# The value product of a cross-attention stage in two parts for each four units, each behind the first scores of a unit

### What is the reference?

```python
xq = q.reshape(b, s, N_KV_HEADS, N_REP, HEAD_DIM)
xk = k.reshape(b, t, N_KV_HEADS, HEAD_DIM)
xv = v.reshape(b, t, N_KV_HEADS, HEAD_DIM)
scores = jnp.einsum('bsgrd,btgd->bgrst', xq, xk) / math.sqrt(HEAD_DIM)
scores = scores + mask
probs = jax.nn.softmax(scores.astype(jnp.float32), axis=-1).astype(q.dtype)
out = jnp.einsum('bgrst,btgd->bsgrd', probs, xv)
```

### What does the change do?

TensorE did part r = 0 of the value product at the end of unit j = 0, part 1 at the end of unit 1, parts 2 and 3 at the end of unit 2. Now it does parts 0 and 1 in unit 1, parts 2 and 3 in unit 2, in each directly behind the first half of the scores of the unit three ahead and before the transposes of banks 0 and 1. The other engines' programs are untouched.

```diff
+    VALUES_AT = ((), (0, 1), (2, 3), ())
...
+            def ahead_of(it, n, s, half):
+                if n + AHEAD < NB:
+                    scores(it, n + AHEAD, s, half)
+                elif it < last_it:
+                    scores(it + 1, n + AHEAD - NB, 1 - s, half)
+
             def body(it, s):
                 for n in range(NB):
                     qt, j = n // R, n % R
-                    ahead = n + AHEAD
-                    for half in range(2):
-                        if ahead < NB:
-                            scores(it, ahead, s, half)
-                        elif not (isinstance(it, int) and it == last_it):
-                            scores(it + 1, ahead - NB, 1 - s, half)
-                        if half == 0:
-                            transposes(it, n, 0)
-                            transposes(it, n, 1)
+                    prev = (it, qt - 1, s) if qt else (it - 1, QT - 1, 1 - s)
+                    none = it == 0 and qt == 0
+                    ahead_of(it, n, s, 0)
+                    if not none:
+                        for r in VALUES_AT[j]:
+                            values(*prev, r)
+                    transposes(it, n, 0)
+                    transposes(it, n, 1)
+                    ahead_of(it, n, s, 1)
                     transposes(it, n, 2)
-
-                    prev = (it, qt - 1, s) if qt else (it - 1, QT - 1, 1 - s)
-                    none = isinstance(it, int) and it == 0 and qt == 0
-                    if not none and j < 3:
-                        values(*prev, j)
-                        if j == 2:
-                            values(*prev, 3)
```

### What does the profiler show before the change?

One profiled execution on the slowest core, in us unless ns is written; L12 is line 12 of the kernel. 1 busy time (PEld: TensorE's weight loads), 2 busy tenths in 40 slices (PEclk: granted clock), 3 DMA queues, 4 the chain that ended last, 5 costly groups with the idle time before them and its releaser, 6 DMA issues. The chain is left out here.

```text
span 3185.1 us, 56836 instructions
## 1 busy us (share of the span) xinstructions
PE 2997.7 (94%) x20536; PEld 2246.0 (71%) x20536; DVE 2364.9 (74%) x5371; ACT 2091.7 (66%) x3973; POOL 475.6 (15%) x388
## 2 busy tenths in 40 slices
PE   7999999789999898799999999999999999999677
PEld 6887888656666677577777777777777777777555
DVE  6444443289999444788888888888888888888688
ACT  2111211189999310699999999999999999999222
POOL 1210121000000000121212112121212121210320
PEclk9999999899999999899999999999999999999887
DMA  5434343499998688321212122121212121210502
GB/s 177 140 119 144 99 143 106 125 227 222 225 221 209 209 254 237 74 67 34 67 34 67 42 59 54 47 64 37 67 34 67 34 67 34 67 41 21 156 1 106
DMA packets 334053, 334.03 MB, mean 105 GB/s; under 512 B 17681, under 2 KB 251857, under 8 KB 333393
## 3 DMA queue, kind: packets, MB, share of 16 engines
q1 hardware_dynamic: 333776, 330.40, 38.6%
HBM read 229.67 MB, written 100.66 MB: 104 GB/s over the span
## 5 line engine op out<-in xcount | busy, mean ns | idle before, releaser
L1202 ACT ACTIVATE d_prob<-d_prob,d_nmax 128x1608 f32<-128x1608 f32 x512 | 835.9, 1633 | 17.9 <-DVE d_nmax L1266 17.9
L1119 PE MATMUL d_T<-d_ident,d_prob 128*128 128x128 f32 x6144 | 838.1, 273 | 1.4 <-ACT d_PT L1213 0.8
L1119 PEld LDWEIGHTS d_T<-d_ident,d_prob 128*128 128x128 f32 x6144 | 733.2, 141 | 57.5 <-issue 11.9
L1213 ACT ACTIVATE d_PT<-d_T 128x512 f32<-128x512 f32 x1024 | 595.5, 593 | 150.3 <-PE d_T L1119 149.1
L1266 DVE CUSTOM_DVE_ANT_0 d_prob<-d_SC,cross_mask 128x804 f32<-128x804 f32 x512 | 508.7, 994 | 217.1 <-PE d_SC L1102 216.7
L1102 PE MATMUL d_SC<-cross_K,d_Q 128*128 128x402 f32 x2048 | 643.1, 395 | 16.0 <-DMA d_x<-x 15.1
L1266 DVE CUSTOM_DVE_ANT_0 d_prob<-d_SC,cross_mask,d_nmax 128x804 f32<-128x804 f32 x512 | 535.6, 1046 | 0.6 <-PE d_SC L1102 0.4
L1102 PEld LDWEIGHTS d_SC<-cross_K,d_Q 128*128 128x128 f32 x2048 | 309.7, 191 | 255.0 <-issue 129.5
L1141 PE MATMUL d_O<-d_PT,d_V 128*32 128x512 f32 x3072 | 408.9, 605 | 0.3 <-ACT d_PT L1219 0.3
L637 ACT ACTIVATE b_prob<-b_prob,b_nmax 128x128 f32<-128x128 f32 (+3 forms) x512 | 283.7, 555 | 136.5 <-DVE b_nmax L691 135.6
L1277 DVE COPY d_PT<-d_T 128x512 f32<-128x512 f32 x512 | 351.0, 686 | 4.8 <-PE d_T L1119 4.8
(11 more groups left out here) (177 smaller groups left out, 3974.7 us busy)
## 6 DMA issues: line engine op xcount, KB each, us to landing
cross_kraw<-in_ctxT SPq DMA_DIRECT2D x128, 201.0 KB, 3.7
a_wraw<-in_wqkvT SPq DMA_DIRECT2D x48, 512.0 KB, 6.1
qk_hi<-a_st_hi SPq DMA_DIRECT2D x64, 256.0 KB, 2.4
qk_lo<-a_st_lo SPq DMA_DIRECT2D x64, 256.0 KB, 2.3
b_Q<-qk_hi SPq DMA_DIRECT2D x64, 256.0 KB, 5.1
b_Q<-qk_lo SPq DMA_DIRECT2D x64, 256.0 KB, 6.5
b_K<-qk_hi SPq DMA_DIRECT2D x64, 256.0 KB, 7.9
b_K<-qk_lo SPq DMA_DIRECT2D x64, 256.0 KB, 8.6
```

The costliest lines, as they stand in the source:

```text
L1119: last = nc.tensor.transpose(T[:, b, c * P:(c + 1) * P], prob[:, n % RING, (4 * g + c) * P:(4 * g + c + 1) * P], ident[:, :])
L1202: nc.scalar.activation(prob[:, n % RING, :], prob[:, n % RING, :], ACT.Exp, bias=nmax[:, s, 1, n:n + 1], scale=-1.0, accum_out=rsum[:, s, ...
L1213: nc.scalar.activation(PT[:, qt % 2, 4 * g:4 * g + 4, j * P:(j + 1) * P], T[:, slot_of(use), :].rearrange("p (c t) -> p c t", t=P), ACT.Co ...
```

### What were the times without the change?

| what | value |
|---|---|
| time, median of 3 runs | 3181.34 us (3180.45 to 3185.06) |
| the profiled execution: its time, its span | 3186.83 us, 3185.1 us |
| TensorE matmul busy, whole span | 2997.7 us, 94% |
| VectorE, ScalarE busy, whole span | 2364.9 us (74%), 2091.7 us (66%) |
| stretch 1900 to 2300 us, inside stage d: TensorE, VectorE, ScalarE busy | 399.85, 347.34, 364.38 of 400 us |
| the same stretch: granted TensorE clock | 1.00 |
| 1500 to 2900 us: VectorE idle, waiting for scores (433 units) | 174.0 us |
| 1500 to 2900 us: ScalarE idle, waiting for transposes | 125.1 us |

### What was predicted before the run?

TensorE's order of work was taken to set the pace, ScalarE's chain bounding the way out. Per group 1.22 us added, less about 0.25 gained and 0.27 to 0.5 saved, taken as 0.55: 70 us, for 3251 us (3212 to 3285).

### Did it help?

Slower: a run takes 3.9% more time than it did.

The changed kernel takes 3305.77 us (median of 4 runs, 3301.95 to 3309.24) against 3181.91 us for the kernel before on the same chip: ratio 1.0388, interval 1.0370 to 1.0406. That is 123.9 us more, or 0.97 us for each of the 128 groups of four units.

The account below looks back on a forecast made before the run.

Parts of the forecast that it names:

- ScalarE's chain: From unit 2's last transposes to the way out: ScalarE's fixed order allows no start before 3.95 us, about 4.1 with signalling.
- TensorE has no gap, VectorE has a little room: Cross-attention stage: TensorE's order of work sets the pace, 128 turns per group of four units; VectorE and ScalarE have little room.
- The saved switch: One of three visits to the 32-column value tiles goes: 0.27 us saved per group, perhaps 0.5 if entering behind scores is free.
- 1.22 us added: Value parts 2 and 3 leave the stretch before the way out and are paid in unit 2 ahead of its transposes.
- 0.25 us gained on ScalarE's side: The stretch from unit 2's last transposes to the way out, 4.34 us before, shrinks to about 4.1 us.
- The rival that ScalarE's chain does not bind: ScalarE's chain shortens or does not bind; only 0.27 us times 128 counts: 3147 us; chance of over 0.2% faster 0.13.

### Why was the prediction wrong in its size?

**The direction, and ScalarE's chain: right.** A group of four units (0 to 3) ends with the way out, in which TensorE turns back the value product O of the four units before, once ScalarE has copied it to SBUF. The prediction said that the way out can't follow the last transposes of unit 2 faster than ScalarE's fixed order allows (evacuate, exponentiate, evacuate, copy O), about 4.1 us where TensorE's own work is about 3.0 us. The changed kernel shows 3.96 us, with TensorE waiting in each group. This is the main cause of the measured outcome: the 1.22 us of value parts 2 and 3 were moved out from beside a chain that did not get shorter. Letting ScalarE do the exponential of the next unit 0 ahead of the evacuation of unit 2's last transposes, with nothing else changed, took 94.5 of the 124 us away (3211.3 us); putting parts 2 and 3 back behind the last transposes of unit 2 took 104 us away (3201.7 us).

**"TensorE has no gap, VectorE has a little room": the step that failed.** The prediction weighed one chain alone, let the rest of the group run at TensorE's own speed, and so put the cost of taking part 0 out of unit 0 at nothing. From the way out to the first scores of unit 1 TensorE's work without that part is 2.43 us (measured with ScalarE's exponential and VectorE's reciprocal and product both moved), but VectorE needs 2.73 us for its reduction, reciprocal, product and first maxima, counted from the way out, before the bank for those scores is free: 2.79 to 2.88 us in the changed kernel. This term, about 0.35 us in a group, was missing. Moving the reciprocal and the product behind the maxima, on VectorE alone, gave 40.5 us back, 0.32 us in a group (3265.3 us). An engine's share of busy time (VectorE 347.34 of 400 us) says nothing of such a chain.

**The saved switch: right in sum, wrong in place.** The forecast took 0.27 to 0.5 us of saved switches off the side that sets the time. Without its waits the changed group would take about 12.49 us, an estimate from rows: 7.12 from the scores of unit 1 on, 2.43 behind the way out, and 2.94 up to the way out (0.35 us for the first four transposes, then the 2.59 us that the kernel before took from 2003.92 to 2006.51). That is 0.39 us less than the 12.88 us before. From the way out to the next unit 2's transposes, 2.43 + 7.12 is 1.01 us more than the 3.57 + 4.97 before, where 1.22 us of work came in: only 0.21 us was saved there. The rest, about 0.2 us, fell inside the stretch in which TensorE now waits for ScalarE, where it is worth nothing.

**The sum.** Forecast: 1.22 us added, 0.25 us gained on ScalarE's side, 0.27 to 0.5 us saved, 0.55 us in all, 70 us. Shown: 1.22 added, 0.38 gained, 0.2 saved, 0.35 lost to VectorE, 0.99 us in all; times 128 that is 127 us, against 124 us measured. So two terms went wrong: VectorE's wait, which was left out, and the saving, of which only half counted. The gain on ScalarE's side, 0.13 us larger than forecast, went the other way. Both reorderings together reach 3166.8 us, 0.56% below the kernel before, so waits are what the change cost. In that kernel the stretch up to the way out still takes 3.20 us, 0.26 us above TensorE's own 2.94 us; the saving of 0.39 us less these 0.26 us, times 128, is 17 us, where 16 us were measured. That the 0.56% is the switch saving and not the reorderings by themselves is read from the trace of the kernel before, where neither chain holds TensorE; no run tried them there.

The rival that ScalarE's chain does not bind, so that only the saved switch counts (3147 us), was refuted by TensorE's wait for ScalarE in every group. What is left open is a small share: with parts 0 and 1 ahead of unit 1's transposes, and parts 2 and 3 back at the end of unit 2, the kernel stayed 18.6 us above the one before. VectorE's wait and ScalarE's later start both lie in it, and they were not taken apart.

The Trainium skill's page "Perfetto Trace Analysis", section "Optimizing Scalar/DVE Operations", advises: "If Scalar/Vector aren't saturated, but are causing bubbles on other engines, breaking up instructions may allow work to be completed sooner." This case agrees in its premise: both engines have idle time (ScalarE was busy for 337.15 and VectorE for 321.51 of 400 us) and yet hold TensorE. No run here broke up an instruction; ordering whole instructions differently gave 94.5 and 40.5 us.

### What carries over to other kernels?

When work of the saturated engine is moved, ask at each place that it leaves what ran beside it: there the other engine's chain, taken from the trace by start and end, becomes the lower bound of the stretch. Do this for every place that is emptied, since the waits of separate stretches add. A saving counts only in a stretch that the saving engine itself sets. Before giving such an order up, look at whether the chain has a link that may go earlier or later: two reorderings on engines with room turned a loss of 3.9% into a gain of 0.6%.

### What did the runs show of the hardware?

The switch to the 32-column value tiles costs less behind scores than behind transposes. Entering behind four transposes took 0.53 us against 0.35 to 0.395 us for the four alone; behind scores it took 0.54 to 0.55 us (2012.70 to 2013.24, 2008.64 to 2009.19) against 0.45 us from scores to transposes, and eight transposes right behind the value parts took 0.85 us instead of 0.79 us.

TensorE's printed idle time understates its waits. The wait for ScalarE is 0.73 us in the row, while start to start it is 1.32 us where four transposes need 0.35 us, about 0.97 us. The wait for VectorE is printed in 28 of 101 groups only; in most of the others 0.70 us pass from the four transposes ahead of it to the scores, where 0.35 us are needed, with no idle time printed. The Trainium skill's page "Perfetto Trace Analysis", section "Tensor Engine Instruction (MATMUL, LD_WEIGHTS)", says that the end of a TensorE record is estimated from the size of the instruction, not observed. These rows fit that: four transposes are printed 0.60 us long (2001.80), and the next work starts 0.35 us behind their start.

The waits, about 1.4 us in 14, did not lower TensorE's granted clock: 1.00 in the middle of the stage before and after.
